# A two-layer graph kernel on eight cores: inputs and output laid out by partition, V and O tiles in one load

## The chip, the cores and the metric

The kernel runs on the eight cores of one Trainium2 chip. Each core takes 4 of the 32 batches and the full set of weights; the cores exchange nothing. The metric is the device time of the slowest core in microseconds (us). The host's work on the arrays before and after the launch is not in it.

## The reference, cut to what matters

For each batch x is 256 channels by 512 columns. Layer 0 is an attention over columns with a fixed channel mixing `adj`; layer 1 builds a 256x256 kernel matrix per batch out of two projections and mixes the channels with it.

```python
h = relu(layernorm(x))                                # over the 512 columns
# layer 0 (wm is adj)
q, k = wq . h, wk . h                                 # over channels
att = softmax(leaky_relu(q[:, None, :] + k[:, :, None]), axis=-1)
x = x + relu(adj @ (h @ att.T) + bm[:, None])
# layer 1 (mask is adj)
h = relu(layernorm(x))
z_l, z_g, v = h @ W_lang.T, h @ W_grav.T, h @ W_V.T
A_l = relu(cosine(z_l, z_l)) * not_eye
A_g = exp(-dist2(z_g, z_g) / (2 sigma^2)) * not_eye
K = w * row_norm(A_l * adj) + (1 - w) * row_norm(A_g * adj)
x = x + (K @ v) @ W_O.T
```

## The kernel before, in words

**Tiling.** A batch is two tiles of 128 channels (partitions) by 512 columns; a weight of 512 x 512 is four tiles of 128 rows by 512. A tile in float32 is 256 KB. Nearly every product is made in three matmuls of a high and a low part of both operands (`three`, L645 to L648): ScalarE rounds a tile to its high part, VectorE or GpSimd subtracts to get the low part. W_V and W_O are first multiplied with each other on the chip (`wov_part`, L824; sixteen parts, one for each of four output tiles and each of four row tiles), so that layer 1 has one product where the reference has two. So W_V and W_O are needed early and their buffers are free again early.

**Order.** No loop sets the order: each engine has its own list of calls, written out by hand, and semaphores join them. SyncE (SP) issues all the DMAs, in the order of L226 to L250: batch 0 and the extended adjacency `adj_ext` in halves by turns, the eight tiles of W_V and W_O by turns, batch 1 (two tiles), `adj`, W_lang (two loads of two tiles), batch 2 (two tiles), W_grav (two loads of two tiles), batch 3 (two tiles), then small ones. Stores follow from L251.

**Buffers that are shared.** `x_res` holds the four batches. Before batches 2 and 3 are loaded, their place holds the four tiles of W_O (L103). `k_both`, as `k_rows`, holds the four tiles of W_V first, then the four tiles of W_grav, then the kernel matrices. So SP has to wait before it may write there:

```python
def load_x(n, t):                       # L192
    if n >= 2:
        sp.wait_ge(s_wlo[O], NB)        # all four low parts of W_O made
def load_weight(k, c):                  # L210
    if k == GRAV:
        sp.wait_ge(s_wlo[V], 2 * c + 2)
```

**The calls that the prediction follows.** ScalarE makes the high parts of W_V and W_O in `weight_high` (L356), each as its tile lands. GpSimd makes the low parts of W_V (`weight_low`, L303, recorded at L305), VectorE those of W_O (`weight_low`, L969, recorded at L963 as `v_lo`). The low parts of the product of the two are `wov_low` (L973, recorded at L963 as `wov_lo`). VectorE takes the statistics of a tile of x in `stats` (L990, recorded at L995); for layer 0 this waits for the tile's DMA. Around batch 3 VectorE's list reads: `p_low(0, 0)`, `stats(0, 3, 0)` (L1274), `qk_take(1, 0..3)`, `wov_low(2)` (L1279), `q_tops(1)`, `stats(0, 3, 1)`. TensorE's list there reads: `adj_h(1, 0..3)` (L676), `rz_to_row(0)`, `q_row(1, s_ovlo, 3)` (L864), `wov_part(3, 2)`, ... The condition of `q_row(1)` is the third `wov_low`, so TensorE can't pass that point before VectorE has passed `stats(0, 3, 0)`, whose input is a load.

In DRAM x is (batch, channel, column), and weights are (row, column): a partition's run in a load is one row of 2,048 bytes (1,024 for `adj`, 1,032 for `adj_ext`).

Of the kernel before, what the change touches and what calls it, by code (L numbers as in the profile page):

```python
# [4 lines left out]
CORES = 8  # L5


def adjacency_two_layer_kernel(nc: bass.Bass, x, adj, adj_ext, bm_t, w_v, w_o_t, w_lang_t, w_grav_t,
                               gate_logit, log_sigma, out):


# [11 lines left out]
    B, C, N = x.shape  # L23
    CB, NB = C // 128, N // 128
    LN_EPS, TINY = 1e-5, 1e-8
    SLOPE = 0.01
    CE = C + 2
# [1 line left out]
    V, O, LANG, GRAV = 0, 1, 2, 3  # L29

    with ExitStack() as ctx:
        def sb(name, shape, dt=fp32):
            return ctx.enter_context(nc.sbuf_tensor(name, shape, dt))

        def sem(name):
            return ctx.enter_context(nc.semaphore(name))
# [6 lines left out]
        adjz = sb("adjz", [128, CB, C])  # L43
# [3 lines left out]
        ae_f = sb("ae_f", [128, CB, CE])  # L47
# [4 lines left out]
        x_res = sb("x_res", [128, B, CB, N])  # L52
# [12 lines left out]
        h2 = sb("h2", [128, 2, CB, N])  # L65
# [33 lines left out]


        k_rows = k_both[:].rearrange("p k b t n -> p (k b t n)").rearrange("p (a n) -> p a n", a=NB)
        w_dram = (w_v, w_o_t, w_lang_t, w_grav_t)
        w_f = (k_rows, x_res[:, 2:4].rearrange("p b t n -> p (b t) n"), h2[:].rearrange("p b t n -> p (b t) n"),  # L103
               k_rows)
        w_hi, w_lo = (z_hi, v_hi, lang_hi, grav_hi), (z_lo, v_lo, lang_lo, grav_lo)


# [28 lines left out]

        s_aef = [sem("s_aef0"), sem("s_aef1")]
        s_adjl, s_bm, s_gs = sem("s_adjl"), sem("s_bm"), sem("s_gs")
        s_w = [[sem(f"s_w{k}{c}") for c in range((NB, NB, 2, 2)[k])] for k in range(4)]
        s_xin = [[sem(f"s_xin{n}{t}") for t in range(CB)] for n in range(B)]  # L140
        s_stored = sem("s_stored")

        s_ident, s_half, s_adjz = sem("s_ident"), sem("s_half"), sem("s_adjz")
# [1 line left out]
        s_whi = [sem(f"s_whi{k}") for k in range(4)]  # L145
        s_wlo = [sem(f"s_wlo{k}") for k in range(4)]
# [39 lines left out]

        @block.sync
        def _(sp):
            x_v = x.rearrange("b (t p) n -> b p t n", p=128)
            out_v = out.rearrange("b (t p) n -> b p t n", p=128)  # L190

            def load_x(n, t):  # L192
                if n >= 2:
                    sp.wait_ge(s_wlo[O], NB)
                sp.dma_start(x_res[:, n, t], x_v[n][:, t]).then_inc(s_xin[n][t], 16)

            def load_ae(t):
                sp.dma_start(ae_f[:, t], adj_ext.rearrange("(t p) n -> p t n", p=128)[:, t]).then_inc(s_aef[t], 16)

            def load_bm():  # L200
                sp.dma_start(bm_col[:], bm_t).then_inc(s_bm, 16)

            def load_adj():
                sp.dma_start(adjz[:], adj.rearrange("(t p) n -> p t n", p=128)).then_inc(s_adjl, 16)

            def load_scalars():
                sp.dma_start(gate[:, 0:1], gate_logit.to_broadcast([128, 1])).then_inc(s_gs, 16)
                sp.dma_start(sig[:, 0:1], log_sigma.to_broadcast([128, 1])).then_inc(s_gs, 16)

            def load_weight(k, c):  # L210
                m = slice(c, c + 1) if k in (V, O) else slice(2 * c, 2 * c + 2)
                if k == GRAV:
                    sp.wait_ge(s_wlo[V], 2 * c + 2)
                sp.dma_start(w_f[k][:, m], w_dram[k].rearrange("(t p) n -> p t n", p=128)[:, m]
                             ).then_inc(s_w[k][c], 16)

            def store(n, t):
                sp.wait_ge(s_out, CB * n + t + 1)
                sp.dma_start(out_v[n][:, t], x_res[:, n, t]).then_inc(s_stored, 16)

            def store_last(c):
                own = slice(c * N // 2, (c + 1) * N // 2)
                sp.wait_ge(s_out, CB * B + c)
                sp.dma_start(out_v[B - 1][:, CB - 1, own], x_res[:, B - 1, CB - 1, own]).then_inc(s_stored, 16)

            load_x(0, 0)  # L226
            load_ae(0)
            load_x(0, 1)
            load_ae(1)
            load_weight(V, 0)  # L230
            load_weight(O, 0)
            load_weight(V, 1)
            load_weight(O, 1)
            load_weight(V, 2)
            load_weight(O, 2)
            load_weight(V, 3)
            load_weight(O, 3)
# [24 lines left out]
        @block.gpsimd  # L262
        def _(pool):
# [38 lines left out]

            def weight_low(k, t):  # L303
                pool.wait_ge(s_whi[k], t + 1)
                pool.tensor_tensor(w_lo[k][:, t], w_f[k][:, t], w_hi[k][:, t].bitcast(fp32), ALU.subtract  # L305
                                   ).then_inc(s_wlo[k], 1)
# [36 lines left out]
        def _(act):  # L343
            def copy(o, i):
                return act.activation(o, i, ACT.Copy)
# [615 lines left out]
        def _(dve):  # L961
            def minus_hi(o, f, hi):
                return dve.tensor_tensor(o, f, hi.bitcast(fp32), ALU.subtract)  # L963
# [4 lines left out]

            def weight_low(k, t):  # L969
                dve.wait_ge(s_whi[k], t + 1)  # L970
                minus_hi(w_lo[k][:, t], w_f[k][:, t], w_hi[k][:, t]).then_inc(s_wlo[k], 1)

            def wov_low(d):  # L973
                dve.wait_ge(s_ovhi, d + 1)
# [541 lines left out]
```

## Time and profile before

| what | value |
|---|---|
| median of 3 runs | 192.82 us (176.46, 192.82, 193.63) |
| the profiled execution's own time | 177.61 us |
| its span, slowest core (core 4) | 175.4 us |
| spans of the other cores | 170.5 to 174.6 us |
| TensorE busy on core 4 | 164.1 us (94%), 891 matmuls |
| VectorE / ScalarE / GpSimd busy | 71% / 46% / 20% |
| HBM read / written by a core | 6.82 MB / 2.10 MB |

The span runs from the first to the last instruction of a core; the execution's own time is 2.2 us longer than the span of its slowest core. In a row of the timeline the first number is the start in us, the second the duration; `<-` names what was read, and the bracket at the end is the time that the engine stood idle before, with the instruction that ended it. L651 is a transpose of a column to a row by TensorE, L646 to L648 are the three matmuls of a product.

### The profile page before, as it was taken

What the parts mean: (1) busy time and instruction counts of PE and PEld (TensorE: products, weight loads), DVE (VectorE), ACT (ScalarE), POOL (GpSimd) and SP (SyncE); (2) the same over time, 40 slices, a digit from 0 to 9 for tenths busy, and PEclk for the clock granted to TensorE, in tenths of its full rate; (3) what the DMA queues carried; (4) which work ended last, traced back from release to release, by engine and by line L of the source; (5) the groups of instructions that cost most, each with busy time, mean ns of one, the idle gap of its engine ahead of it and who ended that gap; (6) DMA issues with size and microseconds to landing.
All of it is one profiled execution on the core that took longest, in us unless ns stands there. A gap on an engine that the chain in (4) does not pass through costs nothing.

```text
span 175.4 us, 2784 instructions; the slowest of 8 cores (170.5 to 175.4 us)
## 1 busy us (share of the span) xinstructions
PE 164.1 (94%) x891; PEld 139.6 (80%) x891; DVE 124.0 (71%) x360; ACT 80.8 (46%) x163; POOL 35.6 (20%) x46
## 2 busy tenths in 40 slices
PE   6787987599999999999999999999999999999994
PEld 6674856488988888888888888988888988988883
DVE  1689993968999997549793693942990069389873
ACT  3284784266968447454211486405440270243510
POOL 1262652039793020023000050110000010000000
PEclk9999999669999999999999999999999999999999
DMA  5899496000000000000000000000000000021044
GB/s 102 287 304 302 142 222 200 3 2 0 0 4 0 0 2 4 0 0 0 0 4 0 0 0 2 6 0 0 0 4 0 0 0 0 0 85 40 0 179 179
DMA packets 5693, 9.08 MB, mean 52 GB/s; under 512 B 944, under 2 KB 1712, under 8 KB 5680
## 3 DMA queue, kind: packets, MB, share of 16 engines
q1 hardware_dynamic: 5680, 8.92, 16.8%
q8 instruction: 7, 0.11, 0.3%
q14 instruction: 6, 0.05, 0.1%
HBM read 6.82 MB, written 2.10 MB: 51 GB/s over the span
## 4 chain that ended last, share of the span: by engine, by line
PE 76%; DVE 12%; DMA 8%; SPq 1%; issue 1%; ACT 0%; DVEq 0%; ACTq 0%
PE bank L646 20%; PE bank L647 19%; PE bank L648 19%; DMA x_res<-x_dram 8%; PE bank L768 4%; PE bank L769 4%; PE bank L651 3%; DVE bn L995 2%; PE bank L733 2%; PE bank L781 2%; DVE v_lo L963 1%; DVE z_term L1083 1%; PE bank L797 1%; DVE ha_lo L1039 1%; DVE k_pos L1055 1%
## 5 line engine op out<-in xcount | busy, mean ns | idle before, releaser
L1111 DVE SCALAR_TENSOR_TENSOR z_lo<-z_hi,bank 128x512 fp32r<-128x512 f32 x16 | 10.4, 682 | 13.9 <-ACT z_hi L461 13.9
L995 DVE BATCH_NORM_STATS2 bn<-x_res 128x6 f32<-128x512 f32 x16 | 10.7, 686 | 8.2 <-DMA x_res<-x_dram 8.1
L768 PE MATMUL bank<-z_hi 128*128 128x256 f32 x64 | 15.7, 285 | 0.0
L769 PE MATMUL bank<-z_hi,z_lo 128*128 128x256 f32 x64 | 15.5, 283 | 0.0
L461 ACT ACTIVATE z_hi<-bank 128x512 fp32r<-128x512 f32 x16 | 9.0, 599 | 13.8 <-PE bank L648 10.6
L1083 DVE SCALAR_TENSOR_TENSOR z_term<-c_row,col_v,bank 128x512 f32<-128x512 f32 x16 | 11.4, 741 | 4.9 <-ACT bank L414 4.9
L281 POOL TENSOR_TENSOR rstd<-var,minus_half 128x2 f32<-128x2 f32 x7 | 5.6, 793 | 42.3 <-DVE var L1005 42.3
L646 PE MATMUL bank<-p_hi,ha_hi 128*128 128x512 f32 x32 | 13.5, 421 | 0.0
L646 PE MATMUL bank<-ht_hi,lang_hi 128*128 128x512 f32 x32 | 13.0, 406 | 0.0
L647 PE MATMUL bank<-p_lo,ha_hi 128*128 128x512 f32 x32 | 13.0, 405 | 0.0
L646 PE MATMUL bank<-wov_hi,ht_hi 128*128 128x512 f32 x32 | 12.9, 403 | 0.0
L648 PE MATMUL bank<-p_hi,ha_lo 128*128 128x512 f32 x32 | 12.8, 400 | 0.0
L646 PE MATMUL bank<-ht_hi,grav_hi 128*128 128x512 f32 x32 | 12.7, 396 | 0.0
L648 PE MATMUL bank<-ht_hi,lang_lo 128*128 128x512 f32 x32 | 12.7, 395 | 0.0
L647 PE MATMUL bank<-ht_lo,grav_hi 128*128 128x512 f32 x32 | 12.7, 395 | 0.0
L647 PE MATMUL bank<-ht_lo,lang_hi 128*128 128x512 f32 x32 | 12.6, 395 | 0.0
L648 PE MATMUL bank<-ht_hi,grav_lo 128*128 128x512 f32 x32 | 12.6, 395 | 0.0
L648 PE MATMUL bank<-wov_hi,ht_lo 128*128 128x512 f32 x32 | 12.6, 395 | 0.0
L647 PE MATMUL bank<-wov_lo,ht_hi 128*128 128x512 f32 x32 | 12.6, 394 | 0.0
L769 PEld LDWEIGHTS bank<-z_hi,z_lo 128*128 128x128 f32 x64 | 12.2, 191 | 0.1
L768 PEld LDWEIGHTS bank<-z_hi 128*128 128x128 f32 x64 | 12.2, 191 | 0.1
L646 PE MATMUL bank<-ae_hi,h_hi 128*128 128x258 f32 x32 | 9.6, 300 | 2.4 <-DVE ae_lo L963 1.5
(143 smaller groups left out, 437.1 us busy)
## 6 DMA issues: line engine op xcount, KB each, us to landing
x_res<-x_dram SPq DMA_DIRECT2D x8, 256.0 KB, 6.1
out_dram<-x_res SPq DMA_DIRECT2D x7, 256.0 KB, 2.1
k_both<-w_v_dram SPq DMA_DIRECT2D x4, 256.0 KB, 6.1
x_res<-w_o_t_dram SPq DMA_DIRECT2D x4, 256.0 KB, 6.3
h<-w_lang_t_dram SPq DMA_DIRECT2D x2, 512.0 KB, 9.8
k_both<-w_grav_t_dram SPq DMA_DIRECT2D x2, 512.0 KB, 8.6
ae_f<-adj_ext_dram SPq DMA_DIRECT2D x2, 129.0 KB, 3.9
adjz<-adj_dram SPq DMA_DIRECT2D x1, 256.0 KB, 8.1
```

The costliest lines, as they stand in the source:

```text
L281: pool.tensor_tensor(rstd[:, layer, n], var[:, layer, n], minus_half[:], ALU.pow).then_inc(s_rstd[layer], 1)
L461: act.activation(z_hi[:, e], z_bank[kind, i, e][:], ACT.Copy, scale=0.5).then_inc(s_zhi[kind], 1)
L646: pe.matmul(o, a_hi, b_hi, start=first, stop=False)
L647: pe.matmul(o, a_hi, b_lo, start=False, stop=False)
L648: return pe.matmul(o, a_lo, b_hi, start=False, stop=last)
L651: return pe.transpose(o, col.to_broadcast([128, 128]), ident[:])
L733: mm = pe.transpose(ht_bank[CB * n + t][:, d * 128:(d + 1) * 128], h2[:, n % 2, t, d * 128:(d + 1) * 128], ident[:])
L768: pe.matmul(o, z_hi[:, e, m], z_hi[:, e, own], start=e == 0, stop=False)
L769: mm = pe.matmul(o, z_lo[:, e, m], z_hi[:, e, own], start=False, stop=e == NB - 1)
L995: dve.bn_stats(bn[:, layer, n, t], x_res[:, n, t]).then_inc(s_bn[layer], 1)
L1083: dve.scalar_tensor_tensor(out=z_term[:, j % 2], in0=c_row[:, n % 2], scalar=col_v[:, n, j:j + 1], in1=qr_bank[n][:], op0=ALU.max, op1=ALU ...
L1111: dve.scalar_tensor_tensor(out=z_lo[:, e], in0=z_hi[:, e].bitcast(fp32), scalar=-2.0, in1=z_bank[kind, i, e][:], op0=ALU.mult, op1=ALU.add ...
```

## The change

The host lays x, the output and the weights out by partition: x becomes (batch, 128, 2, 512), so that the two tiles of a batch lie side by side in a partition's row, and the weights become (128, 4, 512). W_V and W_O are stacked, so that row tile t of both lies side by side. A batch from 1 on is one load of 512 KB with runs of 4,096 bytes, and so is a pair of row tiles of W_V and W_O, and each of the loads of W_lang and W_grav. Batch 0, `adj_ext` and the stores keep their sizes, with every second run of a partition's row. `adj` goes from two runs of a partition to one of 2,048 bytes.

With it the buffers move: pairs 0 and 1 of W_V and W_O now lie in `k_rows`, pair 2 in the place of batch 2, pair 3 in the place of batch 3. The waits of SP follow: batch 2 waits for three low parts of each, batch 3 for four, W_grav's load c for c + 1. The lists of the other engines stay as they are.

```diff
+        vo_f = (k_rows[:, 0:2], k_rows[:, 2:4], x_res[:, 2], x_res[:, 3])
+        w_f = ([vo_f[t][:, 0] for t in range(NB)], [vo_f[t][:, 1] for t in range(NB)],
+               h2[:].rearrange("p b t n -> p (b t) n"), k_rows)
+        s_vo = [sem(f"s_vo{t}") for t in range(NB)]
+        s_xin = [[sem(f"s_xin{n}{t}") for t in range(1 if n else CB)] for n in range(B)]
...
+            def load_x0(t):
+                sp.dma_start(x_res[:, 0, t], x[0, :, t]).then_inc(s_xin[0][t], 16)
+
+            def load_x(n):
                 if n >= 2:
-                    sp.wait_ge(s_wlo[O], NB)
-                sp.dma_start(x_res[:, n, t], x_v[n][:, t]).then_inc(s_xin[n][t], 16)
+                    sp.wait_ge(s_wlo[V], n + 1)
+                    sp.wait_ge(s_wlo[O], n + 1)
+                sp.dma_start(x_res[:, n], x[n]).then_inc(s_xin[n][0], 16)
...
+            def load_vo(t):
+                sp.dma_start(vo_f[t], w_vo[t]).then_inc(s_vo[t], 16)
...
                 if k == GRAV:
-                    sp.wait_ge(s_wlo[V], 2 * c + 2)
+                    sp.wait_ge(s_wlo[V], c + 1)
+                    sp.wait_ge(s_wlo[O], c + 1)
...
-            load_weight(V, 0)
-            load_weight(O, 0)
...
-            load_x(1, 0)
-            load_x(1, 1)
+            load_vo(0)
+            load_vo(1)
+            load_vo(2)
+            load_vo(3)
+            load_x(1)
             load_adj()
             load_weight(LANG, 0)
             load_weight(LANG, 1)
-            load_x(2, 0)
-            load_x(2, 1)
+            load_x(2)
             load_weight(GRAV, 0)
             load_weight(GRAV, 1)
-            load_x(3, 0)
-            load_x(3, 1)
+            load_x(3)
...
             def weight_high(k, t):
-                act.wait_ge(s_w[k][t if k in (V, O) else t // 2], 16)
-                copy(w_hi[k][:, t], w_f[k][:, t]).then_inc(s_whi[k], 1)
+                act.wait_ge(s_vo[t] if k in (V, O) else s_w[k][t // 2], 16)
+                copy(w_hi[k][:, t], own_f(k, t)).then_inc(s_whi[k], 1)
...
                 if layer == 0:
-                    dve.wait_ge(s_xin[n][t], 16)
+                    dve.wait_ge(s_xin[n][0 if n else t], 16)
```

## Rows read from the trace of the kernel before

**Rows 1.** Page, part 2: TensorE's granted clock in 40 slices, core 4

```profile
PEclk9999999669999999999999999999999999999999
```

**Rows 2.** Spans of cores: span and mean granted clock

```profile
core 1: 173.2 us, clock 0.989
...
core 3: 172.0 us, clock 0.999
core 4: 175.4 us, clock 0.980
...
core 6: 170.5 us, clock 1.000
core 7: 172.1 us, clock 1.000
```

**Rows 3.** Timeline of TensorE, core 4, batch 1's products to the next q row

```profile
25.21 0.36 PE L646 MATMUL bank<-ae_hi,h_hi 128*128 128x258 f32 x1 [0.22 <-POOL h_lo L290]
...
28.98 0.60 PE L651 MATMUL bank<-ident,z_inv 128*128 128x128 f32 x4
32.61 0.45 PE L651 MATMUL bank<-ident,q_top 128*128 128x128 f32 x1 [3.03 <-DVE wov_lo L963]
```

**Rows 4.** Timeline of VectorE, core 4, around the statistics of batch 3

```profile
27.27 0.75 DVE L1072 SCALAR_TENSOR_TENSOR p_lo<-bank,col_c,p_hi 128x512 fp32r<-128x512 f32 x1
30.90 0.69 DVE L995 BATCH_NORM_STATS2 bn<-x_res 128x6 f32<-128x512 f32 x1 [2.88 <-DMA x_res<-x_dram]
...
31.77 0.68 DVE L963 TENSOR_TENSOR wov_lo<-bank,wov_hi 128x512 fp32r<-128x512 f32 x1
```

**Rows 5.** Timeline of TensorE, the same q row on cores 1, 3, 6, 7

```profile
31.48 0.29 PE L651 MATMUL bank<-ident,q_top 128*128 128x128 f32 x1 [2.12 <-DVE wov_lo L963]
...
31.30 0.29 PE L651 MATMUL bank<-ident,q_top 128*128 128x128 f32 x1 [1.57 <-DVE wov_lo L963]
...
29.93 0.29 PE L651 MATMUL bank<-ident,q_top 128*128 128x128 f32 x1 [0.90 <-DVE wov_lo L963]
...
31.54 0.30 PE L651 MATMUL bank<-ident,q_top 128*128 128x128 f32 x1 [1.11 <-DVE wov_lo L963]
```

**Rows 6.** Windows, core 4: PE, PEld, DVE, ACT, POOL busy; PEclk; DMA share; GB/s

```profile
32.60:38.60 6.00, 5.99 (x17) 4.86 (x18) 4.60 (x15) 3.46 (x10) 0.73 (x1) 0.51 0.01 1
```

**Rows 7.** Timeline of SP's DMA issues, core 4

```profile
19.89 0.82 SPq L195 DMA_DIRECT2D x_res<-x_dram  x2
20.75 0.95 SPq L214 DMA_DIRECT2D k_both<-w_grav_t_dram  x2
21.74 0.95 SPq L195 DMA_DIRECT2D x_res<-x_dram  x2
```

**Rows 8.** Timeline of VectorE, core 4: third and fourth low part of W_O

```profile
15.26 0.68 DVE L963 TENSOR_TENSOR v_lo<-x_res,v_hi 128x512 fp32r<-128x512 f32 x1
...
19.20 0.66 DVE L963 TENSOR_TENSOR v_lo<-x_res,v_hi 128x512 fp32r<-128x512 f32 x1
```

**Rows 9.** DMA, core 4: from issue to landing (median, us) of issues at 19.89 and 21.7 to 22.3

```profile
x_res<-x_dram SPq DMA_DIRECT2D x1, 256.0 KB, 2.6
...
x_res<-x_dram SPq DMA_DIRECT2D x2, 256.0 KB, 9.2
```

**Rows 10.** Windows, core 4, columns as in rows 6: the DMA queue's four stretches

```profile
6.00:18.90 12.90, 9.99 (x65) 8.20 (x63) 11.05 (x25) 8.27 (x20) 6.03 (x5) 1.00 0.94 305
...
14.50:15.40 0.90, 0.50 (x2) 0.48 (x3) 0.86 (x5) 0.02 (x1) 0.00 (x0) 1.00 1.07 288
...
18.90:20.90 2.00, 2.00 (x10) 1.65 (x9) 2.00 (x8) 1.56 (x4) 0.81 (x1) 1.00 0.18 34
...
21.00:31.50 10.50, 7.81 (x46) 6.38 (x44) 7.43 (x22) 6.01 (x10) 3.96 (x6) 1.00 0.75 199
```

**Rows 11.** Timeline, core 4, the opening: second half of batch 0, first product

```profile
6.57 0.69 DVE L995 BATCH_NORM_STATS2 bn<-x_res 128x6 f32<-128x512 f32 x1 [1.60 <-DMA x_res<-x_dram]
...
9.12 0.39 PE L646 MATMUL bank<-ae_hi,h_hi 128*128 128x258 f32 x1 [1.46 <-DVE ae_lo L963]
```

More of the change, by code:

```diff
@@ L5, with adjacency_two_layer_kernel @@
 CORES = 8
-def adjacency_two_layer_kernel(nc: bass.Bass, x, adj, adj_ext, bm_t, w_v, w_o_t, w_lang_t, w_grav_t,
+def adjacency_two_layer_kernel(nc: bass.Bass, x, adj, adj_ext, bm_t, w_vo, w_lang_t, w_grav_t,
                                gate_logit, log_sigma, out):
@@ L138, in adjacency_two_layer_kernel @@
         s_adjl, s_bm, s_gs = sem("s_adjl"), sem("s_bm"), sem("s_gs")
-        s_w = [[sem(f"s_w{k}{c}") for c in range((NB, NB, 2, 2)[k])] for k in range(4)]
-        s_xin = [[sem(f"s_xin{n}{t}") for t in range(CB)] for n in range(B)]
+        s_w = [[sem(f"s_w{k}{c}") for c in range((0, 0, 2, 2)[k])] for k in range(4)]
+        s_vo = [sem(f"s_vo{t}") for t in range(NB)]
+        s_xin = [[sem(f"s_xin{n}{t}") for t in range(1 if n else CB)] for n in range(B)]
         s_stored = sem("s_stored")
@@ L188, in _ @@
         def _(sp):
-            x_v = x.rearrange("b (t p) n -> b p t n", p=128)
-            out_v = out.rearrange("b (t p) n -> b p t n", p=128)
-            def load_x(n, t):
+            def load_x0(t):
+                sp.dma_start(x_res[:, 0, t], x[0, :, t]).then_inc(s_xin[0][t], 16)
+            def load_x(n):
                 if n >= 2:
-                    sp.wait_ge(s_wlo[O], NB)
-                sp.dma_start(x_res[:, n, t], x_v[n][:, t]).then_inc(s_xin[n][t], 16)
+                    sp.wait_ge(s_wlo[V], n + 1)
+                    sp.wait_ge(s_wlo[O], n + 1)
+                sp.dma_start(x_res[:, n], x[n]).then_inc(s_xin[n][0], 16)
             def load_ae(t):
-                sp.dma_start(ae_f[:, t], adj_ext.rearrange("(t p) n -> p t n", p=128)[:, t]).then_inc(s_aef[t], 16)
+                sp.dma_start(ae_f[:, t], adj_ext[:, t]).then_inc(s_aef[t], 16)
             def load_bm():
@@ L203, in load_adj @@
             def load_adj():
-                sp.dma_start(adjz[:], adj.rearrange("(t p) n -> p t n", p=128)).then_inc(s_adjl, 16)
+                sp.dma_start(adjz[:], adj).then_inc(s_adjl, 16)
             def load_scalars():
@@ L223, in store_last @@
                 sp.wait_ge(s_out, CB * B + c)
-                sp.dma_start(out_v[B - 1][:, CB - 1, own], x_res[:, B - 1, CB - 1, own]).then_inc(s_stored, 16)
-            load_x(0, 0)
+                sp.dma_start(out[B - 1, :, CB - 1, own], x_res[:, B - 1, CB - 1, own]).then_inc(s_stored, 16)
+            load_x0(0)
             load_ae(0)
-            load_x(0, 1)
+            load_x0(1)
             load_ae(1)
-            load_weight(V, 0)
-            load_weight(O, 0)
[L232 to L237, printed above, removed]
-            load_x(1, 0)
-            load_x(1, 1)
+            load_vo(0)
[3 more added lines that the diff above has]
+            load_x(1)
             load_adj()
@@ L1493, with rows @@
     share = np.asarray(x).shape[0] // CORES
-    x_parts = [np.ascontiguousarray(np.asarray(x)[c * share:(c + 1) * share]) for c in range(CORES)]
+    def rows(a):
+        return np.ascontiguousarray(np.asarray(a).reshape(-1, 128, np.asarray(a).shape[1]).transpose(1, 0, 2))
+    xt = np.asarray(x)
+    batches, chans, cols = xt.shape
+    xt = xt.reshape(batches, chans // 128, 128, cols).transpose(0, 2, 1, 3)
+    x_parts = [np.ascontiguousarray(xt[c * share:(c + 1) * share]) for c in range(CORES)]
     arrays = {
         "x": x_parts[0],
-        "adj": np.ascontiguousarray(adj),
-        "adj_ext": np.concatenate([np.asarray(adj).T, np.asarray(L0_gnn_wq)[:, None],
-                                   np.asarray(L0_gnn_wk)[:, None]], axis=1),
+        "adj": rows(adj),
+        "adj_ext": rows(np.concatenate([np.asarray(adj).T, np.asarray(L0_gnn_wq)[:, None],
+                                        np.asarray(L0_gnn_wk)[:, None]], axis=1)),
         "bm_t": np.ascontiguousarray(np.asarray(L0_gnn_bm).reshape(-1, 128).T),
-        "w_v": np.ascontiguousarray(L1_gnn_W_V),
-        "w_o_t": np.ascontiguousarray(np.asarray(L1_gnn_W_O).T),
-        "w_lang_t": np.ascontiguousarray(np.asarray(L1_gnn_W_lang).T),
-        "w_grav_t": np.ascontiguousarray(np.asarray(L1_gnn_W_grav).T),
+        "w_vo": np.ascontiguousarray(np.stack([rows(L1_gnn_W_V), rows(np.asarray(L1_gnn_W_O).T)], 2
+                                              ).transpose(1, 0, 2, 3)),
+        "w_lang_t": rows(np.asarray(L1_gnn_W_lang).T),
+        "w_grav_t": rows(np.asarray(L1_gnn_W_grav).T),
         "gate_logit": np.ascontiguousarray(L1_gnn_gate_logit).reshape(1, 1),
@@ L1514 @@
     r = run_bass_kernel_spmd(nc, [{**shared, "x_dram": part} for part in x_parts], core_ids=list(range(CORES)))
-    return np.concatenate([r.results[c]["out_dram"] for c in range(CORES)], axis=0)
+    y = np.concatenate([r.results[c]["out_dram"] for c in range(CORES)], axis=0)
+    return y.transpose(0, 2, 1, 3).reshape(batches, chans, cols)
```

21 lines of the change are left out of this document (10 added, 11 removed).

## The prediction

> **What bounds the kernel now.** I read the page's slices first: TensorE is busy nearly throughout, and its granted clock dips in one place, two slices of 0.6 from 30.7 to 39.5 us [rows 1]. The spans of the cores came next: they differ by up to 4.9 us though all do the same work, and the two longest quoted, cores 4 and 1, also have the lower mean clock [rows 2]. Then the timeline of TensorE on core 4, the slowest, just ahead of the dip. It ends the last product of batch 1's mixing and a row transpose that starts at 28.98, and then stands idle for 3.03 us until 32.61, for a low part of the weights' product, `wov_low(2)` [rows 3]. VectorE's timeline says why that came late: its `p_low(0, 0)` ends at 28.02, and the next call in its list is the statistics of batch 3, whose tile lands at 30.90, so 2.88 us pass idle; `wov_low(2)` stands behind it and starts at 31.77 [rows 4]. So a load holds VectorE, and VectorE holds TensorE.
>
> All cores have this wait, in different lengths: 2.12, 1.57, 0.90 and 1.11 us on cores 1, 3, 6 and 7 [rows 5]. After it TensorE hardly stops, so I measure the rest by subtraction, span less the start of this q row: 140.6 us on core 6 and on core 7, 140.7 on core 3, 141.7 on core 1, 142.8 on core 4 [rows 2, 3, 5]. The two that waited over 2 us pay 1.1 and 2.2 us more, and they are those with the lower clock. On core 4 the clock granted from 32.60 to 38.60 is 0.51, which is the 1.2 GHz level and not the 2.4 GHz one, while TensorE is busy 5.99 of 6.00 us [rows 6]. Core 4 therefore pays the wait twice: about 2.6 us of idle time that could go, and 2.2 us of slow clock behind it.
>
> Why the load is late: SP issues batch 2 only at 19.89, W_grav at 20.75 and batch 3 at 21.74 [rows 7]. It had waited for all four low parts of W_O; the fourth runs from 19.20 to 19.86 [rows 8]. By then the queue had run dry: 34 GB/s from 18.90 to 20.90, against 305 GB/s from 6.00 to 18.90 [rows 10]. After the restart it moved 199 GB/s on average to 31.50 [rows 10], and the two halves of batch 3 took 9.2 us from issue to landing, where batch 2's first took 2.6 [rows 9], as W_grav's 1.05 MB lies ahead of them.
>
> **The change part by part.** *Waits of SP.* Batch 2's place now holds only pair 2 of W_V and W_O, so SP may load it after the third low part of each. VectorE's third ends at 15.94 instead of 19.86 [rows 8]; GpSimd's of W_V is done by then. Batch 2 is thus issued near 16.0, 3.9 us earlier, while W_lang is still moving. W_grav follows at once, its conditions long met. Batch 3 still waits for 19.86, but it is behind W_grav's data anyway. The 2 us of dry queue go, and so does the restart.
>
> When does batch 3 land then? From 18.90 there remain batch 2 (0.52 MB), W_grav (1.05) and batch 3 (0.52), 2.10 MB. At 305 GB/s [rows 10] that takes 6.9 us, to 25.8. From the last byte to the landing I add 0.9: not below nothing, and not above 1.8, which is the 2.6 of rows 9 less 0.26 MB at 305 GB/s; I take the middle. That gives 26.7, in bounds of 25.8 and 27.6. VectorE wants it at 28.02 [rows 4]. The wait is gone, with 1.3 us to spare. If the queue still moves at 199 GB/s, it ends at 29.4; that is the first rival.
>
> *What is late next.* With the statistics at 28.02, VectorE would come to `qk_take(1, 3)` before TensorE has ended `adj_h(1, 3)`. That work starts at 25.21, on GpSimd's low part of h, which no moved load touches, and ends just before 29.2 [rows 3]. Then `qk_take` and `wov_low(2)`; the q row comes 0.84 us after `wov_low` starts [rows 3, 4]. So the q row starts near 30.05 on core 4, 2.55 us earlier, and some 0.45 us of idle time stay, limited by products and not by loads. No core with a wait up to 1.57 lost its clock [rows 2, 5], so it stays at 2.4 GHz. I use the same 0.4 to 0.45 us for every core.
>
> *Spans.* Core 4: 30.05 + 140.6 = 170.7. Core 7, which opens latest: 31.54 - (1.11 - 0.4) + 140.6 = 171.4. Core 6: 29.93 - 0.5 + 140.6 = 170.0. Core 1: 31.48 - 1.7 + 140.6 = 170.4. The slowest is about 171.4 instead of 175.4.
>
> *Pairs of W_V and W_O.* Eight loads become four of the same bytes in nearly the same order. A tile of W_V now waits for its partner too. For one load's worth of 0.26 MB that is 0.84 us at 305 GB/s at most, at least nothing. ScalarE rounds O1 before V1, as before, so only V2 is delayed; behind it ScalarE idles on core 4 for VectorE's arguments anyway. I take nothing.
>
> *Batches as one load.* The first statistics of batches 1 to 3 wait for both halves: 0 to 0.84 us later than the first half. Batch 3's landing above already counts both. Batch 1 is there before VectorE asks for it. Batch 2's first half now lands at 22.5 [rows 7, 9]; as one load it ends 0.52 MB behind W_lang, at 18.9 + 1.7 + 0.9 = 21.5, so both halves come earlier than the first does now.
>
> *Runs of 4,096 bytes.* I take the rate as unchanged. The nearest row is `adj`, whose runs are half as long: while it moved, 14.50 to 15.40, the queue made 288 GB/s against 305 overall [rows 10]. Half the run cost at most 6%, so twice the run should give between nothing and 6% more, which only lands batch 3 earlier than it is needed.
>
> The Trainium skill, in "Perfetto Trace Analysis", section "DMA Optimizations", says that going from 2 KB to 4 KB can raise throughput dramatically, and right beside it that splitting a load lets the work on it start sooner. The first is not what the row of `adj` suggests; by it batch 3 would land earlier still and the sum stay as it is. By the second the joined halves cost their lag, which the sum takes as covered.
>
> *Opening and stores.* Batch 0 and `adj_ext` keep size and place in the queue; their runs now lie at twice the distance. Unknown, so bounded: the second half makes VectorE wait 1.60 us and TensorE 1.46 [rows 11]. I take no shift. Stores are of the same size, and I take no shift for them either.
>
> *Sum.* The profiled execution took 177.61, 2.2 more than its longest span. 171.4 + 2.2 = 173.6 us. The runs shown are 176.46, 192.82 and 193.63; my sum stands against 177.6, which is 0.7% above the lowest and 8% below the median, so it forecasts the change of an execution like the profiled one.
>
> **Rivals.** (1) *The rate stays at 199 GB/s*: the poor stretch was contention and not the restart. Against it: 305 GB/s in the same queue before. Batch 3 lands at 29.4 on core 4, the q row follows 1.71 later as now [rows 3, 4], at 31.1; the idle time of 1.5 us leaves the clock up. One us more on the slowest core: about 174.6. (2) *The clock falls all the same*, on one core, from the remaining gaps: 173.6 + 2.2 = 175.8. Against it are cores 3, 6 and 7. (3) *The opening is faster*: with fewer and longer transfers behind it the second half of batch 0 comes 0.9 us earlier, within the 1.60 us that VectorE waits: 172.7. For it, only that this wait exists. (4) *Slower: the opening is late.* Batch 0 and `adj_ext` are read with gaps, beside loads of 512 KB, and the second half lands d later. Everything behind shifts by d, and TensorE's idle 1.46 us before its first product [rows 11] grows beyond the 2.12 that cost core 1 its clock [rows 5] once d passes 0.7: another 2.2 us. This beats the gain from d = 1.8 on; at d = 3 it is 178.8, at 6 it is 181.8. That the change does nothing, because SP stays blocked, is ruled out by the new conditions.
>
> **How the numbers follow.** Forecast 0.56, rivals (1) 0.17, (2) 0.09, (3) 0.08, (4) 0.10. The range is 171.8 to 177.8: from somewhat below rival (3) to the mild half of rival (4). Two per cent, about what a measurement of this kernel can tell from no change, is 174.1 from 177.6 and 172.9 from 176.46; the forecast lies between, so I give 0.36 of its chance to faster and 0.20 to the same. With 0.03 of (1) and all of (3), faster is 0.47. Same: 0.20, 0.14 of (1), (2), and 0.04 of (4), 0.47. Slower is the rest of (4), 0.06.
>
> **What would show it.** Right: batch 2 issued near 16 us; no dry stretch of the queue near 20; batch 3 landing before 28; no VectorE idle time ended by that load; the q row with under 0.6 us of idle time on every core; the granted clock at 1.0 from 30 to 40; spans within 1.5 us of each other near 171. Wrong: a wait for batch 3 that is still there (rival 1), slow matmuls without it (rival 2), or a first product that starts other than near 9.1 us (rivals 3 and 4).

## The result and the profile after

The median of 14 runs is 175.26 us, beside 177.84 us for 14 runs of the kernel before. The ratio is **0.9888, 95% interval 0.9854 to 0.9922**: about 1.1% faster, where 2.3% was forecast, and less than the two per cent that the prediction set between the same and faster. In some executions of either kernel two or more cores ran at a mean clock near 0.84, the ratios leave these executions out, and an "undisturbed core" is below one that kept more than 0.97. The changed kernel's other nine have a median of 173.99 us, the other eight of the kernel before 176.59. Its profiled execution took 173.99 us too, with a span of 171.8 (forecast: 173.6 and 171.4).

First the clock and DMA slices of the page (core 2, the slowest) and the spans of five cores, which answer to [rows 1, 2]:

```profile
PEclk9999999999999999999999999999999999999999
DMA  4999980000000000000000000000000000030054
```

```profile
core 0: 169.9 us, clock 0.999
core 1: 171.0 us, clock 1.000
core 2: 171.8 us, clock 0.998
core 3: 171.7 us, clock 1.000
core 4: 171.2 us, clock 1.000
```

No slice has a lowered clock, and the spans of all eight (169.8 to 171.8) differ by 2.0 us, not by 4.9. The DMA slices are full up to 26 us, with no hole. Then core 4, by the timelines of SP, VectorE and TensorE, as [rows 7, 4, 3] (line numbers are 2 higher than before, SP's 6 to 10):

```profile
16.49 0.33 SPq L201 DMA_DIRECT2D x_res<-x_dram  x1
16.91 1.13 SPq L224 DMA_DIRECT2D k_both<-w_grav_t_dram  x2
20.39 0.33 SPq L201 DMA_DIRECT2D x_res<-x_dram  x1
```

```profile
28.10 0.68 DVE L997 BATCH_NORM_STATS2 bn<-x_res 128x6 f32<-128x512 f32 x1
28.70 0.35 DVE L1037 COPY qk<-bank 128x2 f32<-128x2 f32 x3
29.60 0.16 DVE L1037 COPY qk<-bank 128x2 f32<-128x2 f32 x1 [0.55 <-PE bank L650]
29.68 0.68 DVE L965 TENSOR_TENSOR wov_lo<-bank,wov_hi 128x512 fp32r<-128x512 f32 x1
```

```profile
25.66 0.36 PE L648 MATMUL bank<-ae_hi,h_hi 128*128 128x258 f32 x1 [0.22 <-POOL h_lo L292]
...
29.40 0.60 PE L653 MATMUL bank<-ident,z_inv 128*128 128x128 f32 x4
30.52 0.29 PE L653 MATMUL bank<-ident,q_top 128*128 128x128 f32 x1 [0.52 <-DVE wov_lo L965]
```

Batch 2 is issued 3.4 us earlier. The statistics of batch 3 follow `p_low` without a wait, VectorE waits for products instead (0.55 us), and the q row's idle time is 0.52 us, not 3.03. All eight cores have 0.52 or 0.53, but for cores 2 and 5 (0.90, 0.73). In the stretch of [rows 6] the clock is now 1.00:

```profile
32.60:38.60 6.00, 5.95 (x29) 4.78 (x27) 6.00 (x15) 5.12 (x12) 3.90 (x5) 1.00 0.01 1
```

What is new, and not welcome, is on core 2, the slowest. VectorE's timeline, then the windows of its DMA queue (columns as in [rows 6]; the last is GB/s):

```profile
23.40 0.69 DVE L997 BATCH_NORM_STATS2 bn<-x_res 128x6 f32<-128x512 f32 x1 [1.80 <-DMA x_res<-x_dram]
```

```profile
6.00:14.00 8.00, 8.00 (x56) 7.33 (x54) 6.32 (x17) 5.21 (x9) 4.01 (x4) 1.00 1.01 298
14.00:16.00 2.00, 0.78 (x5) 0.41 (x4) 1.66 (x4) 1.27 (x5) 0.58 (x1) 1.00 1.02 257
16.00:18.00 2.00, 1.92 (x11) 1.67 (x12) 2.00 (x6) 2.00 (x6) 1.17 (x1) 1.00 1.03 174
18.00:20.00 2.00, 2.00 (x11) 1.65 (x10) 2.00 (x9) 1.71 (x4) 0.78 (x2) 1.00 0.91 350
20.00:24.00 4.00, 4.00 (x19) 3.19 (x17) 2.20 (x6) 3.10 (x6) 1.76 (x3) 1.00 1.06 405
```

Batch 2 was issued at 15.29 and landed 8.1 us later, so VectorE waited 1.80 us for it. From 16 to 18 us, while W_lang moves, the queue makes 174 GB/s with its engines fully busy, and 405 GB/s from 20 to 24. Every core has this dip (146 to 211 GB/s). The opening has moved as well. VectorE's first statistics on cores 1 and 0:

```profile
5.62 0.69 DVE L997 BATCH_NORM_STATS2 bn<-x_res 128x6 f32<-128x512 f32 x1 [5.62 <-DMA x_res<-x_dram]
```

```profile
3.64 0.69 DVE L997 BATCH_NORM_STATS2 bn<-x_res 128x6 f32<-128x512 f32 x1 [3.64 <-DMA x_res<-x_dram]
```

On cores 1, 3, 4 and 6 VectorE starts on the first half of batch 0, which it waits for, at 5.0 to 5.6 us, on the others at 3.6 to 3.9; before it was 3.5 to 4.1 on all.

### The profile page after: what moved, and what is told of

The parts are those of the page before. It is cut to its first block, busy times and chain, and to the rows that moved or that the text cites. A ratio compares the mean times of both kernels' runs of the same rounds, so it can differ in the third digit from the quotient of the medians.

```text
span 171.8 us, 2781 instructions; the slowest of 8 cores (169.8 to 171.8 us)
## 1 busy us (share of the span) xinstructions
PE 162.8 (95%) x891; PEld 139.0 (81%) x891; DVE 123.6 (72%) x360; ACT 80.7 (47%) x163; POOL 35.4 (21%) x46
## 4 chain that ended last, share of the span: by engine, by line
PE 76%; DVE 13%; DMA 5%; issue 3%; ACT 2%; POOL 0%; DVEq 0%; POOLq 0%; ACTq 0%; SPq 0%
PE bank L648 18%; PE bank L649 18%; PE bank L650 18%; DMA x_res<-x_dram 5%; PE bank L770 4%; PE bank L771 4%; PE bank L665 4%; PE bank L653 2%; DVE z_term L1085 2%; PE bank L735 2%; PE bank L783 2%; DVE k_pos L1057 2%; DVE p_lo L1074 2%; DVE bn L997 1%; DVE wov_lo L965 1%
## 5 line engine op out<-in xcount | busy, mean ns | idle before, releaser
L648 PE MATMUL bank<-p_hi,ha_hi 128*128 128x512 f32 x32 | 13.0, 405 | 0.0
L649 PE MATMUL bank<-p_lo,ha_hi 128*128 128x512 f32 x32 | 12.5, 390 | 0.0
L297 POOL TENSOR_TENSOR r_norm<-sq_lm,minus_half 128x2 f32<-128x2 f32 x4 | 2.8, 719 | 41.8 <-DVE sq_lm L1131 41.8
```

What stands on the lines that cost most here:

```text
L648: pe.matmul(o, a_hi, b_hi, start=first, stop=False)
L649: pe.matmul(o, a_hi, b_lo, start=False, stop=False)
```

## The experiments

Four questions: do the waits or the layout carry the gain, what does the layout cost, does the load cost time only because VectorE's list has it ahead of `wov_low(2)`, and was the execution that the forecast started from a usual one? The runs were on several chips, so each ratio is to the kernel before on the same chip.

### The waits without the layout, and the layout without the waits

The kernel before with the places and conditions of the change, but rows of 2,048 bytes and separate loads (`e1_waits_only`, and again as `e11_waits_only`; the diff is cut to the new places and the wait for batches 2 and 3, and W_grav's wait is as in the change):

```diff
+        vo_f = (k_rows[:, 0:2], k_rows[:, 2:4], x_res[:, 2], x_res[:, 3])
-                    sp.wait_ge(s_wlo[O], NB)
+                    sp.wait_ge(s_wlo[V], n + 1)
+                    sp.wait_ge(s_wlo[O], n + 1)
```

The changed kernel with batch 2 behind all four low parts of W_O again (`e2_old_wait`):

```diff
-                    sp.wait_ge(s_wlo[O], n + 1)
+                    sp.wait_ge(s_wlo[O], NB)
```

> The kernel before with its layout in DRAM, its runs of 2,048 bytes and its separate loads, and only the places of the buffers and the waits of SP taken from the change. Theory (the gain is the earlier issue of batch 2 and what follows it in the queue): ratio to before 0.988, as the whole change, batch 2 issued near 16 us, the queue without a dry stretch, no VectorE idle time over 0.5 us ended by batch 3. Rival (the longer runs and joined loads carry the gain): ratio 0.997 to 1.003, batch 3 landing after 29 us.

> The changed kernel, with batch 2 waiting for all four low parts of W_O as before. Theory (waits of SP): the queue is dry again for 2 us near 20; with runs of 4,096 bytes it may restart faster, so batch 3 lands between 27 and 31 us, and the ratio to before is 0.993 to 1.003. Rival (longer runs carry it): ratio 0.988, batch 3 landing before 28 us in spite of the dry stretch.

Measured on one chip: the waits alone 0.9926 (0.9896 to 0.9957), short of the 0.988 expected; the layout with the old wait **1.0092** (1.0056 to 1.0129), above the 0.993 to 1.003 expected. The layout by itself is slower than before. Its timelines on core 4 show the old pattern back, with batch 2 and batch 3 both late (SP issues batch 2 at 20.11):

```profile
23.79 0.70 DVE L997 BATCH_NORM_STATS2 bn<-x_res 128x6 f32<-128x512 f32 x1 [1.27 <-DMA x_res<-x_dram]
31.67 0.69 DVE L997 BATCH_NORM_STATS2 bn<-x_res 128x6 f32<-128x512 f32 x1 [2.41 <-DMA x_res<-x_dram]
```

The execution of the waits alone that was profiled here took 909 us: on seven cores TensorE's products lasted several times as long as elsewhere, at a granted clock of 1.00 (about 1.0 us for one of 128x258 on core 0, where 0.28 is usual). It is not explained and not used below; the trace of this kernel is a later one.

On this chip 125 of 272 cores of the kernel before had a mean clock under 0.995, and 71 of 88 of the waits alone; in the profiles of `e2_old_wait`, `e3_stats_late` and `e4_out_tiles` six to eight cores have 0.81 to 0.92 in the two halves of 24 to 30 us. So a part of the gain may have been hidden there. The waits alone were run again, beside the changed kernel, on another chip:

> The changed kernel as the base on this chip: 0.984 to 0.992 of the kernel before; the median span of undisturbed cores 1.3 to 1.8 us under that of the kernel before.

> The kernel before with the change's places and waits and no new layout. If the waits carry the whole gain: the median span of undisturbed cores within 0.2 us of the changed kernel's, the ratio within 0.002. If the layout carries part of it: 0.4 us or more above it. If the layout costs: 0.4 us or more below it.

| kernel | median, us | ratio, 95% interval | undisturbed cores, median span | slowest core, median |
|---|---|---|---|---|
| before | 176.27 | 1 | 172.25 | 174.05 |
| changed | 174.14 | 0.9873 (0.9844 to 0.9901) | 170.85 | 171.95 |
| waits alone | 173.75 | 0.9841 (0.9817 to 0.9866) | 170.70 | 171.60 |

The median spans of the changed kernel and of the waits alone differ by 0.15 us, within the 0.2 set for "the waits carry the whole gain", and the ratios overlap. They differ by 0.003, a little over the 0.002 expected, to the side of the waits alone. So the gain is the waits; that the layout costs something beside them is likely and not shown by these numbers. The traces show where it would. From the q row to the end the profiled cores of the changed kernel take 140.7 to 141.1 us here, those of the waits alone 140.5 to 140.7. And in the waits alone, on core 2, the queue has no dip and VectorE waits for no batch from 1 on (line numbers are 9 higher than before):

```profile
14.00:16.00 2.00, 1.61 (x8) 0.89 (x7) 1.91 (x5) 0.52 (x3) 1.20 (x1) 1.00 1.03 303
16.00:18.00 2.00, 1.25 (x8) 1.06 (x8) 1.71 (x4) 2.00 (x6) 0.42 (x1) 1.00 0.96 314
```

```profile
22.26 0.69 DVE L1004 BATCH_NORM_STATS2 bn<-x_res 128x6 f32<-128x512 f32 x1
```

### What slows W_lang

W_lang alone back to rows, and W_lang as two whole halves with runs of 4,096 bytes and no gaps, beside the changed kernel (diffs cut to one line each: the host's array of the first, the load of the second):

```diff
-        "w_lang_t": rows(np.asarray(L1_gnn_W_lang).T),
+        "w_lang_t": np.ascontiguousarray(np.asarray(L1_gnn_W_lang).T),
```

```diff
-                sp.dma_start(w_f[k][:, m], w_dram[k][:, m])
+                sp.dma_start(w_f[k][:, m], w_dram[k][:, m] if k == GRAV else w_dram[k][c])
```

> The changed kernel once more, as the base of the other three on this chip: 0.984 to 0.992 of the kernel before, undisturbed cores at 171 us (the median over cores and runs), W_lang at 150 to 250 GB/s between 14 and 20 us.

> The changed kernel with W_lang alone as in the kernel before: tiles of 128 rows, runs of 2,048 bytes, no gaps. Theory (the read of W_lang by runs of 4,096 bytes with gaps is what slows the queue): the queue keeps near 300 GB/s from 14 to 20 us, batch 2 lands by 21.5 us after an issue near 16, VectorE does not wait for it on any core, the q row of batch 1 has 0.55 us of idle time at most; 0 to 0.003 lower than the changed kernel on this chip. Rival (the slow stretch belongs to the time or the place in the queue, as W_grav in the kernel before had one too): it stays at 150 to 250 GB/s.

> The changed kernel with each half of W_lang as one whole piece of 512 KB: runs of 4,096 bytes as in the change, but no gaps. If the gaps are what slows W_lang: near 300 GB/s from 14 to 20 us, as in the run with rows. If the length of the run is it: 150 to 250 GB/s, as in the changed kernel. If neither, both this run and the one with rows keep the slow stretch.

From 16 to 18 us, windows of the changed kernel (core 7), of W_lang by rows (core 4) and of W_lang by whole halves (core 3):

```profile
16.00:18.00 2.00, 1.25 (x9) 1.09 (x9) 1.76 (x4) 2.00 (x7) 0.47 (x1) 1.00 1.02 172
```

```profile
16.00:18.00 2.00, 1.25 (x10) 0.97 (x9) 1.66 (x5) 1.91 (x6) 0.09 (x1) 1.00 0.98 305
```

```profile
16.00:18.00 2.00, 1.63 (x7) 1.44 (x8) 2.00 (x5) 2.00 (x7) 0.88 (x1) 0.67 1.09 310
```

Over eight cores: 150 to 223, 256 to 305, and 286 to 348 GB/s. So in these three traces the dip goes with the gaps, not with the length of the run: each half takes 4,096 of every 8,192 bytes. The rival (the place in the queue) is out for this stretch. But the time did not follow: the median span of the undisturbed cores was 171.1, 171.2 and 171.05 us (28, 28 and 26 cores). Another stretch, at 20 to 24 us, got slower instead (248 and 107 GB/s in its two halves on core 4 by rows), and one or another batch was late again on five cores by rows and three by halves, so the expectation that VectorE would not wait failed. Nor do gaps decide it alone. W_grav has the same gaps, and in the changed kernel it moves in the 405 GB/s of 20 to 24 us. And in other traces with the same gaps in W_lang some cores have no dip: 355 and 293 GB/s from 16 to 18 us on cores 0 and 1 of `e5_after_again`, 351 on core 7 of `e4_out_tiles`, where the other six and seven have 168 to 238. What has to come to the gaps is open.

### Statistics of batch 3 later

The kernel before, with `stats(0, 3, *)` and `moments(0, 3)` behind `arguments(1)` in VectorE's list, so that `wov_low(2)` no longer stands behind the load:

```diff
-            stats(0, 3, 0)
             qk_take(1, 0)
...
-            stats(0, 3, 1)
             q_maximum(1)
-            moments(0, 3)
             arguments(1)
+            stats(0, 3, 0)
+            stats(0, 3, 1)
+            moments(0, 3)
```

> The kernel before, loads untouched, with VectorE's statistics of batch 3 moved behind arguments(1), so that no call which TensorE needs stands behind that load. Theory (the load costs only through VectorE's order): TensorE's idle time before the q row under 0.6 us on every core, ratio to before 0.985 to 0.990, as the change. Rival (the loads themselves, or the clock, cost time in another way): ratio 0.995 or more.

Measured 0.9966 (0.9933 to 0.9999), outside the 0.985 to 0.990 and where the rival had it. The idle time at the q row did go, to 0.53 us at most on every core; but TensorE then waits further on, on core 2 0.30 us for `p_low` and 0.44 us for the low part of h of batch 3:

```profile
30.52 0.30 PE L651 MATMUL bank<-ident,q_top 128*128 128x128 f32 x1 [0.52 <-DVE wov_lo L963]
...
33.70 0.50 PE L646 MATMUL bank<-p_hi,ha_hi 128*128 128x512 f32 x1 [0.30 <-DVE p_lo L1072]
...
39.55 0.38 PE L646 MATMUL bank<-ae_hi,h_hi 128*128 128x258 f32 x1 [0.44 <-POOL h_lo L290]
```

In the changed kernel and in the later trace of the waits alone, core 2 has neither of these two waits. Together they are 0.74 us, and the waits alone were 0.0040 lower on this chip, 0.7 us. So the load's place in VectorE's list was the cause of TensorE's stop, and moving work out of its way gives back less than making the load early, since the late load delays its own users.

### Stores and opening

The changed kernel with the output by whole tiles, then (on another chip) with batch 0 and `adj_ext` by whole tiles, with batch 2 ahead of W_lang's second half, and with all of these and `wov_low(2)` ahead of the last `qk_take(1, 3)`:

```diff
-                sp.dma_start(out[n, :, t], x_res[:, n, t])
+                sp.dma_start(out[n, t], x_res[:, n, t])
-                sp.dma_start(x_res[:, 0, t], x[0, :, t])
+                sp.dma_start(x_res[:, 0, t], x0[t])
```

```diff
             load_weight(LANG, 0)
+            load_x(2)
             load_weight(LANG, 1)
-            load_x(2)
             load_weight(GRAV, 0)
-            load_weight(GRAV, 1)
             load_x(3)
+            load_weight(GRAV, 1)
```

> The changed kernel, with the output in DRAM by tiles again (each store one contiguous block). Theory (stores with gaps take longer: after the last VectorE call 2.9 us pass on cores 2 and 3 of the changed kernel, 2.2 on the others and before): that tail is 2.2 us on every core, stores land in 2.1 us, and the time falls by 0 to 0.6 us against the change (ratio to before 0.985 to 0.989). Rival (the long tail is chance): tails over 2.7 us still occur, ratio 0.989.

> The changed kernel again, beside its variants on one chip. If the first comparison holds: 0.985 to 0.992 of the kernel before, spans 170 to 172 us where the granted clock is 1.00, idle time before the q row of batch 1 of 0.5 to 0.9 us. If what the change gives is the wait alone and not a chip's luck, it stays under the kernel with the waits alone (0.9926).

> The changed kernel with batch 0 and adj_ext as whole tiles again, so that their halves are read without gaps. If the gaps are what makes one core of each pair late: the first half of batch 0 lands before 4.2 us on all eight cores, as in the kernel before, and the first product starts by 9.3. If the late opening costs the slowest core time: 0.003 to 0.005 lower than the changed kernel on this chip. Rival (what one core of a pair loses the other wins, and the slowest core is set elsewhere): within 0.002 of it.

> The changed kernel with batch 2 loaded ahead of the second half of W_lang, and batch 3 ahead of the second half of W_grav. Theory: the new wait of VectorE for batch 2 (1.80, 0.87, 0.59, 0.58 us on cores 2, 5, 0, 7 of the changed kernel) comes only from the place in the queue behind W_lang and goes; on core 2 the q row's idle time falls from 0.90 to 0.5 and its span by 0.4 us; 0 to 0.003 lower than the changed kernel. Rival (the waits were hidden anyway, as VectorE waits for TensorE later): no change of the q row.

> Output by whole tiles, batch 0 and adj_ext by whole tiles, batch 2 ahead of the second half of W_lang, and wov_low(2) ahead of the last qk_take of batch 1 in VectorE's list. If the costs are separate terms: 0.4 us from the store's tail, 0 to 0.5 from the opening, 0 to 0.4 from batch 2, 0.5 from the q row, 0.9 to 1.8 us under the changed kernel, a ratio of 0.978 to 0.985, with no idle time over 0.2 us before the q row. Rival (time won early is given back at later waits): within 0.003 of the kernel with output tiles alone (0.9929).

*Stores*: 0.9929 (0.9896 to 0.9961), on the chip of the first two runs, above the 0.985 to 0.989 expected; beside it there is only the ratio of the changed kernel from another chip, so the gain isn't measured as a ratio. What the trace shows: from the end of VectorE's last call to the end of the span, the changed kernel takes 2.87 us on cores 2 and 3 and 2.2 to 2.3 on the others, with whole tiles 2.1 to 2.2 on all (the changed kernel on the chip of the table above: 2.2 to 2.7). The last stores of core 2 land in 2.5 and 1.8 us (groups of issues, KB each, median us to landing; changed kernel, then whole tiles):

```profile
out_dram<-x_res SPq DMA_DIRECT2D x2, 128.0 KB, 2.5
```

```profile
out_dram<-x_res SPq DMA_DIRECT2D x2, 128.0 KB, 1.8
```

*Opening*: with whole tiles the first half of batch 0 lands at 3.60 to 3.86 us on all eight cores, where the changed kernel on the same chip had 4.1 to 5.0 on five, both cores of one pair among them. So it is the gaps that make a core late; the first product, expected by 9.3 us, still starts at 8.2 to 9.8, as the second half now comes later on most cores. What came of it in time was nothing: the median span of undisturbed cores was 171.5 for the changed kernel, 171.6 for whole tiles, 171.0 with batch 2 ahead, and 171.5 for all together (22 to 28 cores each; before 172.8, 78 cores). The expectation of separate terms that add up to 0.9 to 1.8 us fell, and its rival held: time won early was given back at a later wait. With batch 2 ahead of W_lang's second half VectorE waits for batch 2 on no core, but for batch 3 on cores 2, 4 and 7 (0.79, 1.55 and 0.15 us; 0.30 to 1.64 on cores 1, 2, 5 and 6 of the last kernel, where the q row, expected with 0.2 us of idle time at most, has 0.29 to 1.47).

### A version that beats both

The waits alone, in the layout before, with the order of loads as above and `wov_low(2)` ahead of the last `qk_take(1, 3)`; and, as its counterpart in the new layout, the changed kernel with every load and store one whole piece of memory and the same move of `wov_low(2)`. The counterpart keeps the order of loads of the changed kernel and its joined loads, so the two differ in more than the layout:

> No new layout at all: the kernel before with the change's places and waits alone, batch 2 loaded ahead of the second half of W_lang, batch 3 ahead of the second half of W_grav, and wov_low(2) ahead of the last qk_take of batch 1. Theory (the waits carry the gain, and the layout costs some of it at the opening and at the last store): first half of batch 0 by 4.2 us on all cores, 2.2 us from the last VectorE call to the end on all cores, less than 0.2 us of idle time before the q row, 0.980 to 0.988 and at or under the changed kernel. Rival (the layout carries part of the gain): 0.990 to 0.995, as with the waits alone.

> The waits without the new layout, with batch 2 ahead of the second half of W_lang, batch 3 ahead of the second half of W_grav and wov_low(2) ahead of the last qk_take of batch 1: undisturbed cores 0.4 to 0.6 us under the changed kernel's, as they were against it on the last chip (170.6 beside 171.1), a ratio of 0.980 to 0.988 where it can be formed. Rival (that difference was chance among few undisturbed cores): within 0.2 us.

> The changed kernel with every load and store one whole piece of memory (runs of 4,096 bytes where a load has two tiles, no gaps anywhere), and wov_low(2) ahead of the last qk_take of batch 1. If the gaps are what the layout costs: first half of batch 0 by 4.2 us on all cores, 250 GB/s or more from 14 to 20 us, 2.2 us from the last VectorE call to the end, undisturbed cores 0.5 to 1.0 us under the changed kernel's. Rival (the queue's order costs what is left): within 0.2 us of it.

| kernel (chip of the table above) | median, us | ratio, 95% interval | undisturbed cores, median span | slowest core, median |
|---|---|---|---|---|
| old layout, new order | 172.98 | **0.9807** (0.9780 to 0.9834) | 170.50 | 170.80 |
| whole pieces, new layout | 173.81 | 0.9860 (0.9828 to 0.9892) | 170.80 | 171.60 |

The first had 170.60 beside 171.10 for the changed kernel on the chip before (18 and 28 cores). It has no layout of the change in it and is the fastest, 1.2 us under the changed kernel; the spans of its undisturbed cores are 0.35 us lower, a little less than the 0.4 to 0.6 expected, and the slowest core is 1.15 us lower. The first of the two has four executions behind it, the changed kernel six. On core 4 `wov_low` comes before the last `qk_take`, and the q row follows the transposes with no idle time:

```profile
29.41 0.68 DVE L972 TENSOR_TENSOR wov_lo<-bank,wov_hi 128x512 fp32r<-128x512 f32 x1
30.07 0.16 DVE L1044 COPY qk<-bank 128x2 f32<-128x2 f32 x1
```

```profile
29.87 0.60 PE L660 MATMUL bank<-ident,z_inv 128*128 128x128 f32 x4
30.52 0.29 PE L660 MATMUL bank<-ident,q_top 128*128 128x128 f32 x1
```

The whole pieces did mostly as expected in the trace (first half of batch 0 by 4.22 us, tail 2.1 to 2.3, 16 to 18 us at 254 to 350 GB/s; from 18 to 20 us two cores made only 168 and 174, with a DMA share of 0.53 and 0.76), and not in time: 0.05 us lower in the median span, so the rival held. VectorE waits for batch 2 or 3 on three of its cores, on none of the old layout's.

### The kernel before, profiled twice more

> The kernel before, profiled again. If the profiled execution that the prediction started from was an extreme one: the longest idle time before the q row of batch 1 here is 1.5 to 2.6 us and not 3.03, the slowest core's span 173.5 to 174.5 us and not 175.4, the time near 176.3 us. If it was a usual one and the other runs owe their time to something else: a core with 3 us of idle time and two slices at 0.5 or 0.6 of the clock again, span above 175.

> As the run beside it, for eight more cores: of the cores with over 2 us of idle time before the q row, some keep the full clock after it and some don't, if idle time of that length makes the fall possible and does not decide it; all with over 2 us fall and none below, if the prediction's bound between 1.57 and 2.12 us was right.

They took 177.39 and 177.10 us, with slowest cores of 175.2 and 174.9. A wait of about 3 us was usual after all: up to 3.12 and 2.98 us. The q rows of cores 2 and 5 of the first, and what the clock did behind them:

```profile
33.31 0.45 PE L651 MATMUL bank<-ident,q_top 128*128 128x128 f32 x1 [3.12 <-DVE wov_lo L963]
...
32.50 0.29 PE L651 MATMUL bank<-ident,q_top 128*128 128x128 f32 x1 [2.89 <-DVE wov_lo L963]
```

```profile
33.00:36.00 3.00, 2.69 (x7) 2.17 (x8) 3.00 (x11) 1.39 (x5) 0.00 (x0) 0.54 0.00 0
...
33.00:36.00 3.00, 3.00 (x17) 2.47 (x16) 3.00 (x10) 2.38 (x8) 0.00 (x0) 1.00 0.01 3
```

Core 2 falls to the 1.2 GHz level, core 5 with nearly the same wait stays at 2.4 GHz; in the other profile 1.86 us were enough on core 1 and 1.96 us not on core 4. Of the 13 cores in the three profiles of the kernel before with over 1.75 us of idle time there, 10 fell. What a fall costs is read as in the prediction, span less q row: 141.7 to 142.0 us on nine of the ten, 140.5 to 140.8 on the cores that didn't fall there, so some 1.2 us; only core 4 of the first profile paid 2.2.

Batch 3's load is not the only one that can do this. On core 5 of the last profile VectorE waited for batch 2, and TensorE's clock fell behind that, ahead of the q row:

```profile
25.88 0.69 DVE L995 BATCH_NORM_STATS2 bn<-x_res 128x6 f32<-128x512 f32 x1 [3.21 <-DMA x_res<-x_dram]
```

```profile
30.00:33.00 3.00, 3.00 (x20) 3.00 (x19) 2.29 (x10) 1.21 (x2) 0.90 (x2) 0.65 0.06 11
```

The prediction's sum did not look at this wait. In the changed kernel's first trace the longest one for batch 2 is 1.80 us (core 2), and no slice there has a lowered clock.

## Why the prediction was right or wrong

**Right: the mechanism.** SP's wait for all four low parts of W_O was the cause, batch 2 is issued near 16 us (forecast 16.0, measured 16.49 on core 4), the dry stretch of the queue is gone, and batch 3 is there when VectorE asks. It was closer than forecast: issued at 20.39 on core 4, batch 3 took 7.4 us to land, at 27.8 and not 26.7 (bounds 25.8 to 27.6), and VectorE asked at 28.10. The q row of core 4 starts at 30.52, forecast 30.05; the 0.47 are the batch's products, which start 0.45 later (25.66, in [rows 3] 25.21). The waits alone give the same gain, so it is theirs. That the slowest span is 171.8 for 171.4 is in part luck: core 7, for which the 171.4 was worked out, has 170.5, and core 2 is the slowest by two terms that the sum had at nothing, its wait for batch 2 and its last stores.

**Wrong: the size of the gain, and the step is the base of the sum.** The sum removes 4.0 us from "an execution like the profiled one", 177.61. The timed runs of the kernel before are shorter, with medians of 176.2 to 176.7 us on three chips and 174.0 to 174.5 for the slowest core, not 175.4. The clock term may have a share in that: 2.2 us behind the wait were taken from core 4, where a fall usually costs 1.2; but the two later profiles, with falls at the usual price, took 177.39 and 177.10 all the same. The prediction knew a lower run (176.46 stood beside it) and still set its sum against 177.61. On the other side of the ratio the changed kernel is at 173.99, 0.4 above the forecast. Of the forecast 4.0 us 0.9 to 1.4 and 0.4 go that way, and 2.2 to 2.7 are left; measured are 2.0 us by the first ratio (0.0112 of 176.6; its interval is 1.4 to 2.6), 2.6 by the medians 176.59 and 173.99, and 2.1 by the medians of the later chip. Why three profiled executions out of three were over 177, where most timed ones are not, stays open.

**Wrong: the clock's bound.** "No core with a wait up to 1.57 lost its clock", and one with 2.12 that did, was true of the cores quoted and gives no bound between the two: behind 1.86 us it fell, behind 1.96, 2.89 and (in `e2_old_wait`) 2.78 and 3.38 us it stayed. A long wait makes a fall likely and doesn't decide it. For the forecast it did no harm, as the wait went: on the later chip, in the executions with all eight cores undisturbed, 23 of 64 cores of the kernel before had a mean clock under 0.995 (falls at any place), and 2 of 48 of the changed kernel. Rival (2), the clock falling all the same, is what remains in those 2, and in 5 of 72 of the first comparison.

**Wrong: the batches as one load.** That "both halves come earlier than the first does now" put batch 2 at 21.5; on core 2 it lands at 23.4 and VectorE waits 1.80 us, on cores 0, 5 and 7 0.58 to 0.87. It passes on 0.38 us to the q row of core 2 (0.90 for 0.52), 0.21 to that of core 5 (0.73) and nothing elsewhere, since VectorE would wait for products next.

**Wrong: runs of 4,096 bytes.** "Between nothing and 6% more" missed both ways: 350 to 405 GB/s from 18 to 24 us on core 2, 174 from 16 to 18 while W_lang's halves move, against 305. What the row of `adj` couldn't show is that a half of a layout by partition has a gap behind each run. The Trainium skill, "Perfetto Trace Analysis", section "DMA Optimizations", says that going from 2 KB to 4 KB can raise throughput dramatically. The runs here do not show it: the waits alone, at 2,048 bytes, were no slower than the changed kernel (0.9841 and 0.9873). The same section of the Trainium skill says that splitting DMAs may allow some to start sooner. The traces agree with that, but do not test it alone: VectorE waits for a joined batch 2 on four cores of the first trace and, without gaps, for 0.25 us each on two cores of the whole pieces, and on none with the separate loads.

**Off: opening and stores.** Taken as no shift. The first product starts between 7.9 and 9.9 us where it was 8.5 to 9.3, later on one core of each pair and earlier on the other; and with whole tiles at the opening the median span did not move. Rival (4), a late opening, thus has its mechanism seen and its price not. The stores' tail was 0.6 us longer on two cores, the slowest, core 2, among them: that is the 0.4 by which its span is over the forecast, and more. Span less q row says the same: 141.3 us on cores 2 and 3 of the first trace, 140.6 to 140.7 on the other six.

## What to carry to other kernels

Ask of a load's wait which piece of memory it needs, and wait for that piece alone: new conditions on SP, with the buffers placed to match, gave the whole gain here and needed no new layout. Before laying out data by partition for longer runs, look at what one load then reads: if it takes half of each partition's bytes, it has gaps. Here such a load of W_lang mostly moved more slowly, and the layout as a whole gave nothing on top of the waits. Set a forecast against the usual slowest core of several executions and not against the one that was profiled, above all where a clock fall is part of the sum.

## What the runs showed of the hardware that was not expected

- From 16 to 18 us, while W_lang's loads of 512 KB in runs of 4,096 bytes with equal gaps moved, the queues made 150 to 223 GB/s per core on all eight cores of `e8_after_again`; with the same bytes without gaps 286 to 348 (`e10_lang_halves`), with a DMA share of about 0.9 to 1.1 in both. W_grav's loads, laid out alike, showed no such dip, nor did W_lang's on a few cores of other traces (355 GB/s on core 0 of `e5_after_again`).
- With gaps, the first load of the kernel lands 1.2 to 2.0 us later on one core of a pair than on the other in the first trace of the changed kernel, and 0.1 to 2.2 us in the other traces with gaps there; without gaps the two differ by 0.6 us at most in every trace.
- The queue of a core reached 405 GB/s over 4 us (core 2 of the changed kernel, 20 to 24 us) with all eight cores loading, where core 4 made 305 before.
- The clock fell to 0.5 behind 1.86 us of idle time on one core and kept 1.00 behind 3.38 on another, so idle time alone does not tell. Stretches at 0.81, which is neither 0.5 nor 1.0, came on pairs of cores at once (27 to 39 us on cores 4 to 7 of `e4_out_tiles`), with 0.43 us of idle time at the q row.
